# A table lookup by distance and minimum on two engines, and level products of a delta rule in two halves

## The diff under test

The term of the table becomes two steps. ScalarE makes AWAY = |2^100 idx - 2^100 k|, which is 0 where the index is k and at least 2^100 elsewhere, into one of four buffers. VectorE makes W1 = min(AWAY - value, W1), which leaves minus the table's value; the sign is taken out again by the scale -1 of the silu in the lookup feed-forwards for the gate, and the signs of up and down cancel. The terms are spread over the hidden tiles in another way (TERMS). In the delta rule, the product of levels 0 to 5 is made as two matmuls with 64 stationary and 64 moving columns, one for each half of the output's partitions, of which the diagonal blocks are all that is read later; level 6 stays as it is.

```diff
+FAR = 2.0 ** 100
+PENS = 4
+TERMS = ((1, 2, 1, 2, 1, 2), (1, 1, 1, 2, 1, 1))
...
-        W1T = A.take(LW // 2)
+        AWAY = A.take(PENS, LW)
...
+        def terms(hf, m):
+
+            first = sum(TERMS[0]) * hf + sum(TERMS[hf][:m])
+            return range(first, first + TERMS[hf][m])
...
-                rows = P if lv < LEVELS - 1 else P // 2
                 for t in range(4):
                     c = 4 * gr + t
+                    if lv < LEVELS - 1:
+                        for p in range(2):
+                            r = slice(c * P + 64 * p, c * P + 64 * p + 64)
+                            rhs = KQ[:, par, :, r].rearrange("p w (b r s) -> p w b r s", r=2, s=s)[:, :, :, 1, :]
+                            to = bank[b][64 * p:64 * p + 64, t * P:(t + 1) * P].rearrange("p (w h b s) -> p w h b s", w=2, h=2, s=s)
+                            last = pe.matmul(to[:, :, p], KL[:, par, r], rhs, start=True, stop=True)
+                        continue
                     rhs = KQ[:, par, :, c * P:(c + 1) * P].rearrange("p w (b r s) -> p w b r s", r=2, s=s)[:, :, :, 1, :]
-                    to = bank[b][0:rows, t * P:(t + 1) * P].rearrange("p (w b s) -> p w b s", w=2, s=s)
-                    last = pe.matmul(to, KL[:, par, c * P:c * P + rows], rhs, start=True, stop=True)
+                    to = bank[b][0:64, t * P:(t + 1) * P].rearrange("p (w b s) -> p w b s", w=2, s=s)
+                    last = pe.matmul(to, KL[:, par, c * P:c * P + 64], rhs, start=True, stop=True)
...
-                    scale = SM[0:rows, C_GS + m:C_GS + m + 1] if f < 2 else 1.0
+                    scale = SM[0:rows, C_GS + m:C_GS + m + 1] if f < 2 else -1.0
...
+            def away(f, ks):
+
+                if f > 1:
+                    return
+                act.wait_ge(idx_loaded, 16 * (f + 1))
+                act.wait_ge(kb_set, 1)
+                for k in ks:
+                    n = LUTN * f + k
+                    wait(act, lut_acc, 2 * (n - PENS + 1))
+                    act.activation(AWAY[:, k % PENS, :], IDX, ACT.Abs, scale=FAR, bias=KB[:, k:k + 1]).then_inc(lut_away, 1)
+
             def ffn(f, u):
-                silu(f, 0, range(MT))
+                for m in range(MT):
+                    away(f, terms(0, m))
+                    silu(f, 0, [m])
                 ln_copy(u, 1)
-                silu(f, 1, range(MT))
+                for m in range(MT):
+                    away(f, terms(1, m))
+                    silu(f, 1, [m])
...
                 for k in ks:
+                    n = LUTN * f + k
+                    dve.wait_ge(lut_away, n + 1)
                     for b in range(2):
-                        n = 2 * (LUTN * f + k) + b
                         cs = slice(b * LW // 2, (b + 1) * LW // 2)
-                        to = W1[:, cs] if k == 0 else W1T
-                        if k:
-                            dve.wait_ge(lut_acc, n)
-                        last = dve.tensor_scalar(to, IDX[:, cs], float(k), SM[:, C_LUT + k:C_LUT + k + 1],
-                                                 ALU.is_equal, ALU.mult)
-                        if k:
-                            last.then_inc(lut_term, 1)
-                            dve.wait_ge(lut_term, 2 * ((LUTN - 1) * f + k - 1) + b + 1)
-                            last = dve.tensor_tensor(W1[:, cs], W1[:, cs], W1T, ALU.add)
+                        value = SM[:, C_LUT + k:C_LUT + k + 1]
+                        if k == 0:
+                            last = dve.tensor_scalar(W1[:, cs], AWAY[:, k % PENS, cs], value, None, ALU.subtract)
+                        else:
+                            dve.wait_ge(lut_acc, 2 * n + b - 1)
+                            last = dve.scalar_tensor_tensor(out=W1[:, cs], in0=AWAY[:, k % PENS, cs], scalar=value, in1=W1[:, cs],
+                                                            op0=ALU.subtract, op1=ALU.min)
                         last.then_inc(lut_acc, 1)
...
                 for m in range(MT):
                     ffn_hidden(f, 0, [m])
-                    look_up(f, range(2 * m, 2 * m + 2))
-                ffn_hidden(f, 1, range(2))
+                    look_up(f, terms(0, m))
+                ffn_hidden(f, 1, [0])
+                look_up(f, terms(1, 0))
+                ffn_hidden(f, 1, [1])
                 ffn_add(f, u, 0)
                 if u + 1 < count:
                     ln_stats(u + 1, 0)
-                look_up(f, range(2 * MT, 2 * MT + 2))
-                ffn_hidden(f, 1, range(2, 4))
+                look_up(f, terms(1, 1))
+                ffn_hidden(f, 1, [2])
+                look_up(f, terms(1, 2))
+                ffn_hidden(f, 1, [3])
                 if u + 1 < count:
                     ln_norm(u + 1, 0)
-                look_up(f, range(2 * MT + 2, LUTN))
-                ffn_hidden(f, 1, range(4, MT))
+                look_up(f, terms(1, 3))
+                ffn_hidden(f, 1, [4])
+                look_up(f, terms(1, 4))
+                ffn_hidden(f, 1, [5])
+                look_up(f, terms(1, 5))
                 ffn_add(f, u, 1)
```

More of the change, by code:

```diff
@@ L253, in macaron @@
         TICK = sb("tick", [1, 32])
+        KB = sb("minus_far_times_k", [P, LUTN])
         arena = sb("arena", [P, 48320])
@@ L364, in macaron @@
         down_done, y_scaled = sem("down_done"), sem("y_scaled")
-        idx_loaded, lut_term, lut_acc, w1_saved = sem("idx_loaded"), sem("lut_term"), sem("lut_acc"), sem("w1_saved")
+        idx_loaded, lut_away, lut_acc, w1_saved = sem("idx_loaded"), sem("lut_away"), sem("lut_acc"), sem("w1_saved")
+        kb_set = sem("kb_set")
         at_const, at_kv_w = sem("at_const"), sem("at_kv_w")
@@ L1223, in _ @@
             pool.memset(mhalf[:], -0.5).then_inc(consts_set, 1)
+            for k in range(LUTN):
+                last = pool.memset(KB[:, k:k + 1], -FAR * k)
+            last.then_inc(kb_set, 1)
             pool.wait_ge(consts_set, 1)
```

## What the kernel has to compute

```
def _ghost_linear(x, idx, lut):            # lookup feed-forward, LUT_SIZE = 16
    w = lut[idx]                           # idx: int32, 0..15; 688 x 256 three times
    return jnp.einsum('bsh,oh->bso', x, w)
...
def step(S, inp):                          # delta rule, one of 256 steps per sequence
    qt, kt, vt, gt, bt = inp               # (the kernel: 1024 steps of one sequence, 16 heads of 128)
    S = S * gt[..., None]
    pred = jnp.einsum('bhk,bhkv->bhv', kt, S)
    delta = (vt - pred) * bt[..., None]
    S = S + kt[..., None] * delta[:, :, None, :]
    o = jnp.einsum('bhk,bhkv->bhv', qt, S)
    return (S, o)
```

## Baseline

| what | value |
|---|---|
| time, median of 3 runs | 1941.19 us (1941.03 to 1942.9) |
| profiled execution | 1936.57 us, span 1934.5 us |
| busy over the span | PE 1641.7 us (85%), DVE 1380.4 us (71%), ACT 1011.6 us (52%) |
| 520 to 550 us (inside the feed-forward f = 1) | of 30 us: PE 21.41, DVE 28.93, ACT 3.13; clock 0.77 |
| 640 to 700 us (mostly lookup feed-forward, f = 2) | of 60 us: PE 51.00, DVE 18.57, ACT 9.43; clock 0.91 |
| 780 to 1720 us (delta rule) | of 940 us: PE 885.62, DVE 812.29, ACT 653.83; clock 0.99 |
| 1857 to 1934 us (lookup feed-forward, f = 3) | of 77 us: PE 69.56, DVE 12.16, ACT 8.99; clock 0.94 |
| one ScalarE pass over 128 x 1024 in SBUF (line 1060) | mean 1063 ns |

### Profiler output for the unedited kernel

One profiled execution on the slowest core, in us unless ns is written; L12 is line 12 of the kernel. 1 busy time (PEld: TensorE's weight loads), 2 busy tenths in 40 slices (PEclk: granted clock), 3 DMA queues, 4 the chain that ended last, 5 costly groups with the idle time before them and its releaser, 6 DMA issues. The chain is left out here.

```text
span 1934.5 us, 29605 instructions
## 1 busy us (share of the span) xinstructions
PE 1641.7 (85%) x9192; PEld 1132.3 (59%) x9192; DVE 1380.4 (71%) x3762; ACT 1011.6 (52%) x2720; POOL 39.5 (2%) x33
## 2 busy tenths in 40 slices
PE   5777777689687966998999999999999999988678
PEld 2333444354233524776787777777777877777434
DVE  6847999830882238888888888888888888884121
ACT  1015888860100144686667667766776686663210
POOL 0000000000000000000000000000000000000000
PEclk9889899959788978999999999999999999998589
DMA  2022001000101020111110111011101111110010
GB/s 95 0 80 53 9 10 50 1 1 0 72 0 71 1 76 25 42 35 29 51 55 10 54 53 52 16 53 49 50 17 52 54 34 30 44 27 9 1 48 22
DMA packets 83976, 69.18 MB, mean 36 GB/s; under 512 B 58592, under 2 KB 72544, under 8 KB 82544
## 3 DMA queue, kind: packets, MB, share of 16 engines
q1 hardware_dynamic: 83824, 67.30, 11.5%
HBM read 58.32 MB, written 6.98 MB: 34 GB/s over the span
## 5 line engine op out<-in xcount | busy, mean ns | idle before, releaser
L803 PE MATMUL bank<-arena 128*128 128x128 f32 (+1 forms) x1792 | 259.5, 291 | 26.4 <-DVE arena L1506 13.7
L803 PEld LDWEIGHTS bank<-arena 128*128 128x128 f32 (+1 forms) x1792 | 231.0, 188 | 58.9 <-issue 25.1
L592 PE MATMUL bank<-xt,arena 128*128 128x512 f32 (+2 forms) x384 | 198.7, 676 | 61.2 <-DVE arena L1279 43.9
L1448 DVE SCALAR_TENSOR_TENSOR arena<-arena 128x1024 f32<-128x1024 f32 x144 | 184.2, 1279 | 34.2 <-ACT arena L1044 33.4
L752 PE MATMUL bank<-xt,arena 128*128 128x512 f32 x384 | 185.5, 615 | 5.1 <-ACT arena L1036 3.7
L1506 DVE COPY_PREDICATED arena<-arena,bank 128x512 f32<-128x512 int32 x160 | 184.2, 1170 | 0.0
L592 PEld LDWEIGHTS bank<-xt,arena 128*128 128x128 f32 (+2 forms) x384 | 76.9, 207 | 176.5 <-issue 159.2
L1526 DVE TENSOR_TENSOR arena<-arena 128x512 f32<-128x512 f32 x224 | 156.3, 698 | 6.3 <-PE bank L803 5.5
L977 ACT ACTIVATE arena<-arena 128x128 f32<-128x128 f32 x256 | 99.7, 390 | 30.8 <-DVE arena L1381 30.8
L752 PEld LDWEIGHTS bank<-xt,arena 128*128 128x128 f32 x384 | 70.8, 200 | 67.6 <-issue 67.6
L1043 ACT COPY arena<-bank 128x512 f32<-128x512 f32 x96 | 56.6, 589 | 90.5 <-PE bank L752 90.5
(11 more groups left out here) (167 smaller groups left out, 3439.0 us busy)
## 6 DMA issues: line engine op xcount, KB each, us to landing
arena<-zero_scratch SPq DMA_DIRECT2D x29, 512.0 KB, 4.2
arena<-d_w SPq DMA_DIRECT2D x16, 519.0 KB, 6.1
arena<-beta_scratch SPq DMA_DIRECT2D x16, 512.0 KB, 5.3
arena<-f_up SPq DMA_DIRECT2D x2, 1408.0 KB, 6.7
arena<-w_scratch SPq DMA_DIRECT2D x2, 1376.0 KB, 6.1
arena<-f_idx SPq DMA_DIRECT2D x2, 1072.0 KB, 10.1
w_scratch<-arena SPq DMA_DIRECT2D x2, 1072.0 KB, 4.0
arena<-a_wq SPq DMA_DIRECT2D x16, 128.0 KB, 2.6
```

The lines of the kernel that those rows point to most:

```text
L592: last = pe.matmul(bank[2 * w + n % 2][0:rows, :], (WU if f < 2 else WU1R)[:, w, k, m * P:m * P + rows], XT[:, k, hf * HALF:(hf + 1) * HAL ...
L803: last = pe.matmul(to, KL[:, par, c * P:c * P + rows], rhs, start=True, stop=True)
L1448: dve.scalar_tensor_tensor(out=CT[:, x], in0=RAW[:, x, 3 - j:3 - j + S], scalar=DW[:, par, tap:tap + 1], in1=CT[:, x], op0=ALU.mult, op1=A ...
```

## A guess before measuring

VectorE was taken to set the pace in the first two feed-forwards, TensorE (94% busy) with VectorE close behind (86%) in the delta rule. Sum: 1941 - 38 - 9 = 1894 us, range 1872 to 1918.

## Timing with the edit

Run time went down by 3.5%.

The changed kernel takes 1872.38 us (median of 4 runs, 1868.92 to 1875.38), the kernel before 1941.11 us (median of 4): ratio 0.9654, 95% interval 0.9631 to 0.9676, 67 us less. The forecast was 1894 us with a range of 1872 to 1918, so the time is at its low end. The profiled execution takes 1875.38 us (span 1873.4 us, 61 us less than before).

The account below looks back on a forecast made before the run.

Parts of the forecast that it names:

- The table's term: First two feed-forwards: two fused VectorE passes, 2.68 us instead of 4.10 us a term; 19 us counted each, 38 us both.
- The level products: Delta rule: 16 short instructions replace 8 long ones in 192 groups; 38 us of TensorE, of which 9 us counted.
- The strongest way to slower: Delta rule: halves do not overlap, 1.34 plus 0.16 us a group instead of 1.06, ending near 1987 us; slower 0.08.
- leaving the divided mode: Delta rule level products: about 0.16 us charged per group on top of 0.65 us for the new 16 instructions.
- entering the mode: Delta rule level products: may cost as much again as leaving, about 0.16 us; one reason for counting only 9 us.

## Looking back

### Why the prediction was nearly right, and where its terms were too small

**Main cause.** The table's terms cost VectorE less, and in the two ternary feed-forwards VectorE had set the pace. With the table change alone, the level products being as before, the kernel took 1888.82 us, 50 us less (44 to 56), three quarters of the 67 us. The level products gave the other 17 us by the difference of the two ratios. In the traces the delta rule took 1172.9 and 1170.0 us with the old products and 1151.3 and 1158.6 us with the new ones, 11 to 22 us less.

**The table's term, forecast at 38 us, measured 50 us (46 us by the stages of the traces).** The prediction priced a term on VectorE at 4.10 us before and 2.68 us after and then kept 19 of 21 us per feed-forward, because TensorE would become the limit. VectorE's timeline shows both prices. Before (start us, us; the columns of the timeline), two passes of a compare and an addition make a term:

```profile
28.17 0.77 DVE L1317 TENSOR_SCALAR arena<-arena,small_vectors 128x1072 f32<-128x1072 int32 x1
28.98 1.27 DVE L1322 TENSOR_TENSOR arena<-arena 128x1072 f32<-128x1072 f32 x1
30.29 0.78 DVE L1317 TENSOR_SCALAR arena<-arena,small_vectors 128x1072 f32<-128x1072 int32 x1
31.10 1.28 DVE L1322 TENSOR_TENSOR arena<-arena 128x1072 f32<-128x1072 f32 x1
32.41 0.78 DVE L1317 TENSOR_SCALAR arena<-arena,small_vectors 128x1072 f32<-128x1072 int32 x1
```

After, with the tiles' products between the terms:

```profile
25.39 5.06 DVE L1354 SCALAR_TENSOR_TENSOR arena<-arena,small_vectors 128x1072 f32<-128x1072 f32 x4
30.38 0.74 DVE L1313 SCALAR_TENSOR_TENSOR arena<-bank,small_vectors,arena 128x512 f32<-128x512 f32 x1
31.04 2.57 DVE L1354 SCALAR_TENSOR_TENSOR arena<-arena,small_vectors 128x1072 f32<-128x1072 f32 x2
33.53 0.74 DVE L1313 SCALAR_TENSOR_TENSOR arena<-bank,small_vectors,arena 128x512 f32<-128x512 f32 x1
```

A term took 4.24 us before (28.17 to 32.41): each pass starts about 0.04 us after the end of the one it has to wait for. After, two terms take 4.99 us from start to start (25.39 to 30.38), 2.50 us a term, because neighbouring passes overlap at their ends. So the saving is 1.74 us a term, not 1.42 us, and VectorE's busy time in the two feed-forwards fell by 47 us.

What reached the end is made of other parts than the prediction had. Both ternary feed-forwards together, in the traces (the second up to the first product of the next):

| kernel | length, us | TensorE busy | TensorE idle | VectorE busy | clock in the first, second |
|---|---|---|---|---|---|
| before | 225.5 | 161.9 | 63.6 | 168.1 | 0.92, 0.82 |
| changed | 179.7 | 149.2 | 30.5 | 121.2 | 0.92, 0.90 |
| changed, terms placed as before | 185.8 | 148.3 | 37.5 | 121.3 | 0.96, 0.88 |

TensorE's idle time fell by 33 us, of which 7 us are the finer placing (one or two terms behind each tile of both halves, in place of two behind each tile of the first half), which the prediction did not price. The other 13 us are shorter busy time for the same products: most of it lies in the second feed-forward, where the granted clock rose from 0.82 to 0.90 and TensorE's busy time fell from 83.6 to 74.2 us. The prediction had no term for the clock. So its mechanism was right, but that 38 us came near is in part luck: the saving per term was priced too low, the 2 us per feed-forward taken off for TensorE were too few (47 us less of VectorE's work gave 33 us less waiting), and the clock and the placing were left out.

ScalarE's 2.08 us a term was close to the 2.2 us reckoned. It cost something at one place: at the start of the second feed-forward the first silus stand behind distance steps, the first of which waits 3.8 us for the indices, and VectorE's first two products waited 8.8 us for the silus; 1.50 us of waiting for VectorE reached TensorE behind them.

**The level products, forecast at 9 us, measured about 17 us.** The reading that 16 short instructions take about 0.65 us was right: a group holds TensorE for 0.66 us, and with the same 16 instructions ordered by halves it was 0.96 us, so the halves do overlap. The strongest way to slower, no overlap and 1.34 us a group, did not happen, and 0.96 us in line shows its price to be too high. The prediction charged 0.16 us a group for leaving the divided mode and so counted about 0.2 us saved per group (its own terms make 0.25 us). That charge was wrong for the groups that stand between quarter-array products of the last level: there the full-width group had paid it before (1.14 us from start to start, against 0.90 us between full-width products, 1022.38 to 1023.28), and afterwards both kinds take 0.6 to 0.7 us. Among full-width products a part of it is seen. Behind a full-width group, before, the next two steps start 0.22 us apart; behind a new group, after, 0.30 us:

```profile
1023.28 0.38 PE L881 MATMUL bank<-arena 128*128 128x128 f32 x2
1023.50 0.39 PE L882 MATMUL bank<-arena 128*128 128x128 f32 x2
```

```profile
1022.53 0.46 PE L897 MATMUL bank<-arena 128*128 128x128 f32 x2
1022.83 0.39 PE L898 MATMUL bank<-arena 128*128 128x128 f32 x2
```

**Why only part of TensorE's saving in the delta rule reaches the end.** The prediction put TensorE's saving at 38 us and counted a quarter of it, because VectorE is close behind and entering the mode might cost as much again. The first was the right reason, but it holds stretch by stretch, not as one limit. A head's period falls into the level stretch (from the last level of one head to level 3 of the next), a stretch of inversion and state steps, and a stretch of the upper levels. Only the first became clearly shorter: 19.27 us before, 18.01 us after, 1.26 us per head, which is 20 us for 16 heads. Busy time in that stretch of one head, before (length, then us and instructions of PE, PEld, DVE, ACT and POOL, clock, DMA share, GB/s):

```profile
1058.30:1077.60 19.30, 18.77 (x143) 15.90 (x142) 17.54 (x41) 10.48 (x27) 1.63 (x1) 1.00 0.31 110
```

and after:

```profile
1015.66:1033.70 18.04, 16.35 (x207) 12.59 (x206) 17.39 (x40) 10.41 (x27) 1.63 (x1) 1.00 0.32 118
```

Before, TensorE was busy 18.77 of 19.30 us; after, it has 2.4 us less, and VectorE, busy 17.39 of 18.04 us, is the fuller engine. The waits between the two turn round as well. Before, VectorE's waits for TensorE were more than TensorE's for VectorE (us in total, times, longest):

```profile
DVE tick L1505 <- PE bank L803: 0.7, 1, 0.7
DVE arena L1526 <- PE bank L803: 0.3, 1, 0.3
DVE tick L1542 <- PE bank L843: 0.3, 1, 0.3
PE bank L803 <- DVE arena L1506: 0.5, 1, 0.5
```

After, it is the other way:

```profile
PE bank L815 <- DVE arena L1568: 1.1, 2, 0.8
PE bank L815 <- DVE arena L1546: 0.3, 1, 0.3
PE bank L837 <- DVE arena L1546: 0.3, 1, 0.3
DVE tick L1582 <- PE bank L859: 0.3, 1, 0.3
DVE tick L1545 <- PE bank L815: 0.2, 1, 0.2
```

The experiments bear it out. With VectorE's work inside this stretch cut (eight multiplications on one block column, 1.5 us per head), the stretch fell to 16.81 us, where TensorE is the fuller engine again (16.16 us), and the kernel took 1850.31 us, 25 us less than the changed one, 19 us of it in this stretch. With about 50 us of VectorE's work cut elsewhere in the delta rule, 11 us came. With some 24 us of TensorE's work cut outside the chains, nothing came (1871.95 us), and with half of the small transfers left out 5 us, within the measurement.

Over twelve heads TensorE's busy time fell by 31 us and the length by 20 us. The new idle time lies in the level stretch: TensorE was idle there 0.5 us per head before and 1.7 us after, in the mean. In the second stretch, where the products of levels 4 and 5 lie, its busy time fell by only 0.26 us per head (26.83 to 26.57 us), because other products there ran longer at a lower clock, as told next. In the third it is busy 16.48 of 16.5 us before and after, and nothing was cut. What holds the second stretch was not settled: neither engine's load nor the transfers do alone, and the steps of the states, which wait on each other across three engines, were not cut in any run.

**TensorE gave a part back by its clock.** In nine of twelve heads of the changed kernel TensorE's granted clock falls to the lower level for 3.4 us, beginning 0.2 to 2.3 us behind the end of the level stretch; before, in three of twelve. Two windows after, and the same place before (the last three columns are clock, DMA share and GB/s):

```profile
1030.00:1032.00 2.00, 1.41 (x34) 1.19 (x33) 2.00 (x7) 0.80 (x2) 0.00 (x0) 1.00 0.00 0
1034.00:1036.00 2.00, 2.00 (x22) 1.77 (x21) 2.00 (x4) 0.54 (x3) 0.00 (x0) 0.50 0.13 12
```

```profile
1078.00:1080.00 2.00, 1.74 (x14) 1.57 (x14) 2.00 (x5) 0.53 (x3) 0.00 (x0) 1.00 0.14 14
```

In this head TensorE had worked in short groups with waits between them before the clock fell to 0.50, 1.2 instead of 2.4 GHz:

```profile
1026.91 0.77 PE L815 MATMUL bank<-arena 128*64 128x64 f32 x16 [0.84 <-DVE arena L1568]
1030.38 0.70 PE L815 MATMUL bank<-arena 128*64 128x64 f32 x16 [0.34 <-DVE arena L1546]
1031.33 0.69 PE L815 MATMUL bank<-arena 128*64 128x64 f32 x16 [0.25 <-DVE arena L1568]
```

The projections (128x512) of the twelve heads, some of which run in these spells, rose from 606 to 636 ns in the mean, 8.5 us of TensorE. That this lengthened the program is not shown: in the changed kernel the second stretch took 29.67 us in the mean of the nine heads with such a spell and 29.86 us in the other three. With each group's 16 instructions ordered by halves (1879.07 us) the clock fell in five heads of twelve, and its mean over them was 0.99 instead of 0.98; TensorE's busy time grew by 31 us over the twelve heads, and the time by 5 us. How much of that is the clock stays open.

### What to carry to other kernels

Price a step that runs in line on one engine by the distance of starts in the timeline, not by the mean of one instruction: here dependent passes cost more than their means (4.24 against 4.10 us), independent ones less (2.50 against 2.65 us). Where two engines are both near full over a long stretch, cut the stretch into parts and ask in each which one is full; work saved is worth something only in the parts where that engine is the full one, and at most until the other one is. Less work for an engine that already waits in a part gave nothing here. And count the clock: where waiting for another engine goes, the same products may take less time, as in the second feed-forward (0.82 to 0.90), and where new waiting comes, more, as in the delta rule.

### What the runs showed of the hardware

Sixteen float32 instructions with 64 stationary and 64 moving columns and all 128 rows took 0.66 us when neighbours lay in different column halves and 0.96 us when they lay in the same. The Trainium skill's page "TensorEngine Tiling (Array Packing)", section Key Properties, says that tiles operate independently; the trace agrees, 0.66 against 0.96 us. The same section says that a change of the tiling mode drains TensorE. The trace agrees for full and divided (a full group between quarter-array products took 1.14 us from start to start, between full ones 0.90 us), and shows no such cost between 64 by 64 and 128 by 64 products, whose groups follow each other at 0.61 and 0.66 us.

With all products of one column half first, which takes TensorE 0.30 us longer per group, its clock fell to the lower level about the end of the level stretch in five heads of twelve; in the seven kernels with the faster order it was 6 to 11 of twelve. That the order is the cause was not tried further.
